# Second attention: a third of the key-tile pairs masked on GpSimd behind the exponential, value products two pairs behind, six probability buffers

## The chip, the cores and the metric

One Trainium2 chip, eight cores. Cores 0 to 3 work on the first batch entry, cores 4 to 7 on the second; every core computes the whole layer stack for its batch entry up to the last stages and writes 64 of the 256 rows. No core waits for another. The metric is the device time of the slowest core in microseconds, as the median over runs.

Engines are named as the profile does: PE (TensorE matmul), PEld (its weight load), DVE (VectorE), ACT (ScalarE), POOL (GpSimd), SP (SyncE, which issues most DMAs).

## The reference, cut to what matters

Six sublayers on x of shape (2, 256, 256): a cross attention with relative bias, a selective scan, a gated mix, a second cross attention with a mask, a decayed running mean (WKV), and a quantized gated feed-forward. Each adds to x. The change is in the fourth:

```
Q = ln(x) @ Wq.T + bq;  K = ctx @ Wk.T + bk;  V = ctx @ Wv.T + bv      # ctx: 4096 keys, 16 heads of 16
energy = Q K^T / sqrt(16)
energy = where(mask == 0, -1e20, energy)
attention = softmax(energy, axis=-1)
x = x + (attention @ V) @ Wo.T + bo
```

The mask is one 256 x 4096 array, the same for all heads.

## The kernel before, in words

**Steps and pairs.** Both attentions share their code (L = 0 or 1). An attention has 8 steps (k) of two heads each (SH = 2). Keys lie on the partitions: 32 key tiles of 128, taken in 16 pairs (i) in a step. For a pair PE computes the transposed scores into two PSUM banks (`at_pe_scores`, line 708: four matmuls of 256 columns), ACT takes the exponential of 128 x 1024 scores into one of four buffers in SBUF (`at_act_step`, line 875), and PE multiplies with the values, a row of ones among them for the sum (`at_pe_values`, line 725: four matmuls of 17 x 256, float32, shown as eight records). Even pairs use banks 0 and 1, odd ones 2 and 3, so the scores of pair i+2 wait for the exponential of pair i.

**Row maxima ahead.** Beside this, PE computes the scores of a later step in the other layout (queries on partitions, line 675, 512 keys, 32 "units" a step), and DVE takes their maximum with the mask added (`at_dve_unit`, line 772). The maxima are split in three bfloat16 parts by five tiny DVE instructions (`at_dve_top`, lines 819 to 829) and enter the score matmul as three more contraction rows. In steps 0 to 5 and most of 6 there are units of later steps to do; behind that there are none.

**The mask in the second attention.** Six of the sixteen pairs of a step (`ACT_MASKS`) get it from ACT, which writes the mask (0 or -1e20) into the two banks behind the exponential of pair i-2 (line 883); the score matmuls then add to it. The other ten get it from PE: an identity matmul of 512 columns for each of the two tiles (`at_pe_mask`, line 691).

**The order.** Every engine works through its program in order; semaphores tie them. In a step there are eight half-steps j of two pairs. PE's order in one is: a unit, the scores of pair 2j+2, the value product of pair 2j, a unit, the scores of pair 2j+3, two units, the value product of pair 2j+1 (`at_pe_step`; in j = 0 both value products stand at the end). DVE's order: the four units, then in six of eight half-steps one small instruction of the next sublayer (`tm_dve_beside`: in steps 1 to 4 the exponents of the decayed mean; in step 0 parts of the queries; at two places of steps 6 and 7 a chain of nine, `tm_dve_decay`). `at_dve_out` adds the two halves of a step's result once ACT has copied one of them (`at_act_out`).

**Around it.** GpSimd works through: the scan's inputs, the layer norm's power (line 479), selection matrices for the first queries (`q_pool`), again the power, the rounding of the three feed-forward weights (`wq_pool`, nine instructions of 128 x 2048), and nothing more until the last norms. The mask, an int32 array, was turned into 0 and -1e20 in bfloat16 by GpSimd during the first attention (line 1381): one copy by queries (`masks`), one by keys (`maskTs`). Between the scan and the second attention lies the mix (`mix_dve`, `mix_pe`, `mix_act`). PE runs `keep_busy`, matmuls whose result nobody reads, where it would be idle.

Of the kernel before, what the change touches and what calls it, by code (L numbers as in the profile page):

```python
# [7 lines left out]
F32 = mybir.dt.float32  # L8
# [73 lines left out]
ACT_MASKS = (4, 6, 8, 10, 12, 14)  # L82
# [46 lines left out]
def build(nc, A, out):  # L129
    ctx = ExitStack()  # L130
    with ctx:
# [24 lines left out]
        onesf = sb("onesf", [128, 128], F32)  # L156
        bcself = sb("bcself", [96, 32], F32)
# [26 lines left out]
        OT = OTf[:, 0:NG * R].rearrange("p (g r) -> p g r", g=NG)  # L184

# [508 lines left out]
        def at_pe_scores(e, L, k, i):  # L694
# [7 lines left out]
            for p in range(2):  # L702
                t, bank = tile_at(L, 2 * i + p), 2 * (i % 2) + p
                if L == 1 and i not in ACT_MASKS and (k or i >= 2):
                    at_pe_mask(e, t, bank)
                for a in range(SH):
                    q = (SH * k + a) * R
                    m = e.matmul(PS[:, bank, a * T:a * T + T], Kz[b][0:KROWS, h0 + a, t * 128:t * 128 + 128],  # L708
                                 Qz[0:KROWS, q:q + T], start=(L == 0), stop=True, skip_group_check=True)
            m.then_inc(sem("at_scores"), 1)  # L710

        def at_pe_values(e, L, k, i):
# [82 lines left out]
        def at_dve_step(e, L, k):  # L795

            for j in range(PT // 2):
# [3 lines left out]
                for part in range(2):  # L801
# [7 lines left out]
                    if j == 0 and part == 0 and k and L:  # L809
                        at_dve_out(e, L, k - 1)  # L810
# [47 lines left out]
        def at_act_step(e, L, k):  # L858

            for i in range(PT):  # L860
# [3 lines left out]
                e.wait_ge(sem("at_pv"), at_count(L, k, PT, i + 1))  # L864
# [8 lines left out]
                if L == 0 and i % 2 and i < 2 * BIASED:  # L873
                    e.wait_ge(sem("at_biased"), at_count(0, k, BIASED, i // 2 + 1))
                e.activation(probs(i), PS[:, 2 * (i % 2):2 * (i % 2) + 2, :].rearrange("p a n -> p (a n)"), ACT.Exp)\  # L875
                    .then_inc(sem("at_exp"), 1)
                if i == L and k:
# [54 lines left out]
        def at_pe(e, L):  # L932
# [10 lines left out]
            if L:  # L943

                for t in range(4):
# [177 lines left out]
        def ssm_pe(e):  # L1123
# [22 lines left out]
            m.then_inc(sem("ssm_bcps"), 1)  # L1146
# [30 lines left out]
            for n in range(NS):  # L1177
# [12 lines left out]
            y_sum(NS - 1)  # L1190
            keep_busy(e, 4)
# [8 lines left out]
        def ssm_act(e):  # L1200
# [21 lines left out]
            e.activation(tmp, tmp2, ACT.Ln, bias=1.0).then_inc(sem("ssm_ln"), 1)  # L1222
# [27 lines left out]
            for n in range(NS):  # L1250
# [7 lines left out]
                for t in turn(n):  # L1258
                    kv_act_mid(e, 1, *t)
                    kv_act_values(e, 1, *t)  # L1260

# [30 lines left out]
        def ssm_dve(e):  # L1292
# [22 lines left out]
            e.wait_ge(sem("ssm_bcps"), 1)  # L1315
# [8 lines left out]
            e.wait_ge(sem("ssm_ln"), 1)  # L1324
# [42 lines left out]
            proj_dve(e, "ssm", 2)  # L1367

# [161 lines left out]
        def tm_pe(e):  # L1530
# [3 lines left out]
            for w, bank, name in ((wval1, 2, "tm_v"), (wrec1, 4, "tm_r")):  # L1534
                for m_ in range(2):
# [3 lines left out]
                    m.then_inc(sem(name), 1)  # L1539
# [561 lines left out]
```

## Time and profile before

| | us |
|---|---|
| three runs | 760.91, 772.49, 804.65 |
| median | 772.49 |
| span of the profiled execution (core 1, the slowest) | 761.7 |
| spans of the eight cores | 740.1 to 761.7 |
| PE, DVE, ACT, POOL busy | 689.9, 545.3, 440.7, 161.8 |
| second attention, from its first scores to its last value product | about 496 to 726 |
| granted clock there | 0.99 |

The profile gives the span of its execution, from the first to the last instruction of the slowest core, and no time of its own beside it; the fastest of the three runs, 760.91, lies 0.8 under that span. A time from the profile is thus compared with the span. Busy time counts an engine as busy while an instruction is in it; PE's matmuls overlap each other, so what one costs is read from the distance of the starts, not from its length.

### The profile page before, as it was taken

What the parts mean: (1) busy time and instruction counts of PE and PEld (TensorE: products, weight loads), DVE (VectorE), ACT (ScalarE), POOL (GpSimd) and SP (SyncE); (2) the same over time, 40 slices, a digit from 0 to 9 for tenths busy, and PEclk for the clock granted to TensorE, in tenths of its full rate; (3) what the DMA queues carried; (4) which work ended last, traced back from release to release, by engine and by line L of the source; (5) the groups of instructions that cost most, each with busy time, mean ns of one, the idle gap of its engine ahead of it and who ended that gap; (6) DMA issues with size and microseconds to landing.
All of it is one profiled execution on the core that took longest, in us unless ns stands there. A gap on an engine that the chain in (4) does not pass through costs nothing.

```text
span 761.7 us, 12769 instructions; the slowest of 8 cores (740.1 to 761.7 us)
## 1 busy us (share of the span) xinstructions
PE 689.9 (91%) x4690; PEld 328.0 (43%) x4690; DVE 545.3 (72%) x1263; ACT 440.7 (58%) x631; POOL 161.8 (21%) x127
## 2 busy tenths in 40 slices
PE   6859999998998999989888896799999999999986
PEld 3536534443443444555544352144444444444552
DVE  4226489985985994157999958978888877777355
ACT  1424346664664667438656413177877877978821
POOL 1312107005405430006666510530000000000000
PEclk9969979998997999999999998589999999999999
DMA  8997984596796310143663499871770770010000
GB/s 261 227 215 146 211 217 179 82 167 198 113 166 186 108 30 1 49 136 104 192 196 120 140 156 234 153 152 32 118 109 1 113 128 1 1 43 1 1 1 3
DMA packets 54905, 89.33 MB, mean 117 GB/s; under 512 B 5212, under 2 KB 30812, under 8 KB 54284
## 3 DMA queue, kind: packets, MB, share of 16 engines
q1 hardware_dynamic: 54364, 87.77, 50.9%
q8 instruction: 37, 0.61, 0.4%
q10 hardware_dynamic: 480, 0.76, 0.3%
q14 instruction: 24, 0.20, 0.1%
HBM read 68.30 MB, written 20.21 MB: 116 GB/s over the span
## 4 chain that ended last, share of the span: by engine, by line
PE 57%; DMA 14%; DVE 12%; issue 7%; SPq 5%; ACT 3%; POOL 0%; DVEq 0%; POOLq 0%; ACTq 0%
PE PS L725 16%; PE PS L675 14%; PE PS L708 14%; DMA Tz<-bias_vectors 5%; PE PS L691 4%; DMA Pz<-in_w_up 3%; SPq L623 3%; DVE Tz L1341 3%; DVE OT L1361 2%; DMA v_ones<-Pz 2%; DMA Kz<-k_parts 2%; DVE Vz L1349 1%; PE PS L1131 1%; ACT Pz L875 1%; DVE Kz L1349 1%
## 5 line engine op out<-in xcount | busy, mean ns | idle before, releaser
L875 ACT ACTIVATE Pz<-PS 128x1024 f32<-128x1024 f32 x256 | 257.7, 1020 | 90.4 <-PE PS L708 69.7
L675 PE MATMUL PS<-Kz,Qz 96*128 96x512 bf16 x512 | 188.1, 406 | 26.9 <-DMA Kz<-k_parts 12.6
L772 DVE CUSTOM_DVE_ANT_0 Pz<-PS,Tz 128x512 bf16<-128x512 f32 x256 | 167.2, 688 | 40.9 <-PE PS L675 36.5
L708 PE MATMUL PS<-Qz,Kz 99*128 99x256 bf16 x1024 | 172.0, 279 | 5.5 <-ACT Pz L875 4.4
L725 PE MATMUL PS<-Pz,Vz 128*17 128x256 f32 x2048 | 162.0, 390 | 0.1
L769 DVE TENSOR_REDUCE mx<-PS 128x1 f32<-128x512 f32 x224 | 143.5, 684 | 17.8 <-PE PS L675 17.1
L708 PEld LDWEIGHTS PS<-Qz,Kz 99*128 99x128 bf16 x1024 | 99.1, 100 | 74.5 <-issue 12.9
L675 PEld LDWEIGHTS PS<-Kz,Qz 96*128 96x128 bf16 x512 | 48.8, 99 | 145.8 <-issue 64.4
L1381 POOL TENSOR_SCALAR Tz<-Pz 128x1024 bf16<-128x1024 int32 x16 | 58.1, 3629 | 118.3 <-DMA Pz<-in_mask_pieces 117.5
L725 PEld LDWEIGHTS PS<-Pz,Vz 128*17 128x17 f32 x2048 | 38.2, 96 | 69.3 <-issue 56.3
L433 POOL TENSOR_TENSOR Pz<-Pz 128x512 bf16<-128x512 f32 x32 | 37.1, 1159 | 117.0 <-ACT Pz L418 117.0
L691 PE MATMUL PS<-Tz,identb 128*128 128x512 bf16 x160 | 61.8, 390 | 0.0
L479 POOL TENSOR_TENSOR rstd<-vare,nhalf 128x2 f32<-128x2 f32 x5 | 3.5, 705 | 258.5 <-DVE vare L463 258.5
L883 ACT ACTIVATE PS<-Tz 128x1024 f32<-128x1024 bf16 x48 | 49.3, 1028 | 1.5
L485 PE MATMUL PS<-identb 128*128 128x512 bf16 x148 | 40.2, 410 | 5.4 <-DVE identb L1916 5.4
L418 ACT ACTIVATE Pz<-Pz 128x512 bf16<-128x512 f32 x32 | 20.1, 629 | 38.8 <-DVE Pz L428 26.2
L426 DVE TENSOR_TENSOR Pz<-PS,Pz 128x512 f32<-128x512 f32 x16 | 11.1, 691 | 35.6 <-ACT Pz L391 31.5
L766 DVE CUSTOM_DVE_ANT_0 Pz<-PS,Tz 128x512 bf16<-128x512 f32 x32 | 22.0, 686 | 16.2 <-PE PS L675 8.6
L363 PE MATMUL PS<-Tz,Pz 128*128 128x512 f32 x64 | 31.6, 623 | 0.2 <-DVE Pz L426 0.2
L835 ACT ACTIVATE Qz<-PS 3x512 bf16<-3x512 f32 x16 | 9.4, 590 | 37.7 <-PE PS L685 37.6
L381 PE MATMUL PS<-Pz,Tz 128*128 128x256 f32 x128 | 30.6, 385 | 0.0
L363 PE MATMUL PS<-Pz,Kz 128*128 128x512 f32 x64 | 30.2, 594 | 0.0
(233 smaller groups left out, 725.4 us busy)
## 6 DMA issues: line engine op xcount, KB each, us to landing
k_parts<-Pz SPq DMA_DIRECT2D x32, 384.0 KB, 5.4
Kz<-k_parts SPq DMA_DIRECT2D x32, 384.0 KB, 9.1
Kz<-k_parts SPq DMA_DIRECT2D x96, 128.0 KB, 9.8
Pz<-in_mask_pieces SPq DMA_DIRECT2D x16, 512.0 KB, 5.4
Vz<-v_ones SPq DMA_DIRECT2D x24, 272.0 KB, 11.5
Tz<-bias_vectors SPq DMA_DIRECT2D x4, 1280.0 KB, 14.8
v_ones<-Pz SPq DMA_DIRECT2D x8, 544.0 KB, 4.4
Tz<-in_ctxT SPq DMA_DIRECT2D x4, 1024.0 KB, 14.4
```

Of the source, the lines that this page charges most:

```text
L363: i_ = e.matmul(PS[:, 4 + p, :], wk[L][:, k, half * 128:half * 128 + 128], ctxb(L, c)[:, k, :], start=(k == 0), stop=(k == KC - 1))
L433: e.tensor_tensor(kb(L, m % 2, p, 2), kres(L, p), kb(L, m % 2, p, 1), ALU.subtract)\
L485: e.matmul(PS[:, bank, :].rearrange("p (a n) -> p a n", n=128), identb[:, :], identb[:, :].unsqueeze(1).broadcast_to([128, 4, 128]), start ...
L675: e.matmul(PS[:, EARLY[u % 4] if early else unit_bank(L, k, u), :], Qz[0:ROWS, o:o + 128], Kz[b][0:ROWS, h0 + a, c * CH:c * CH + CH], star ...
L691: e.matmul(PS[:, bank, :].rearrange("p (h t) -> p h t", h=SH), identb[:, :], maskTs[:, t:t + 1, :].broadcast_to([128, SH, T]), start=True, ...
L708: m = e.matmul(PS[:, bank, a * T:a * T + T], Kz[b][0:KROWS, h0 + a, t * 128:t * 128 + 128], Qz[0:KROWS, q:q + T], start=(L == 0), stop=Tru ...
L725: m = e.matmul(PS[32 * n:32 * n + VW, 6, 0:T], Vz[:, b, o:o + VW], probs(i)[:, n * T:n * T + T], start=(i == 0), stop=(i == PT - 1), skip_ ...
L769: e.tensor_reduce(to, ps, AX.X, ALU.max).then_inc(sem("at_seen"), 1)
L772: e.tensor_tensor_reduce(junk[:, u % 3, :], ps, masks[:, tt, c * CH:c * CH + CH], 1.0, LOWEST, ALU.add, ALU.max, to).then_inc(sem("at_seen ...
L875: e.activation(probs(i), PS[:, 2 * (i % 2):2 * (i % 2) + 2, :].rearrange("p a n -> p (a n)"), ACT.Exp)\
L883: e.activation(PS[:, 2 * (i % 2):2 * (i % 2) + 2, :].rearrange("p a (h t) -> p a h t", h=SH), maskTs[:, t:t + 2, :].unsqueeze(2).broadcast ...
L1381: e.tensor_scalar(maskall[:, p * 1024:p * 1024 + 1024], maski[p % 2], 0.0, MASKED, ALU.is_equal, ALU.mult).then_inc(sem("mask_done"), 1)
```

## The change

In the second attention, of the sixteen pairs of a step six are now masked by ACT as before (`ACT_MASKS`, other pairs), four by PE (`PE_MASKS`), and six (`POOL_MASKS`) not at all before the exponential: GpSimd takes the exponentials' minimum with 2^60 and multiplies them with 0 or 1 in place (`at_pool_min`, two instructions of 128 x 1024). So that this also holds where a row of the mask has only zeros (then all keys count alike), the zero is 2^-60 in such a row: PE counts the mask's rows in the scan's last two rounds in place of some `keep_busy`, ACT copies the counts, and GpSimd makes `mfull` of them and turns the twelve tiles concerned of `maskTs` into factors (`mask_pool_least`, two instructions for a pair, four pairs ahead of the norm that follows the mix, two behind it). The value products come two pairs later and two pairs at a time (`LAG`), from a ring of six buffers (`RING`; the fifth lies in the second half of `OT`, the sixth in a new tensor). `at_dve_out` and `at_act_out` move from pair 1 to pair 3. The rounding of the third feed-forward weight is spread between GpSimd's masks in step 0. Some semaphores are merged.

```diff
-ACT_MASKS = (4, 6, 8, 10, 12, 14)
+ACT_MASKS = (3, 5, 7, 10, 13, 15)
+PE_MASKS = (1, 4, 9, 11)
+POOL_MASKS = (0, 2, 6, 8, 12, 14)
+
+RING = (4, 6)
+LAG = (0, 2)
...
+        def probs_of(L, n):
+
+            m = n % RING[L]
+            if m == 4:
+                return OTf[:, FI:2 * FI]
+            return extra[:, :] if m == 5 else probs(m)
...
-                if L == 1 and i not in ACT_MASKS and (k or i >= 2):
+                if L == 1 and i in PE_MASKS and (k or i >= 2):
                     at_pe_mask(e, t, bank)
...
             e.wait_ge(sem("at_exp"), at_count(L, k, PT, i + 3))
+            if L == 1 and i in POOL_MASKS:
+                e.wait_ge(sem("at_min"), 2 * at_count(0, k, len(POOL_MASKS), POOL_MASKS.index(i) + 1))
...
-                    if j or part:
+                    if LAG[L]:
+                        if part:
+                            for i in (2 * j, 2 * j + 1):
+                                n = PT * k + i - LAG[L]
+                                if n >= 0:
+                                    at_pe_values(e, L, n // PT, n % PT)
+                    elif j or part:
...
+            if k == STEPS - 1:
+                for i in range(PT - LAG[L], PT):
+                    at_pe_values(e, L, k, i)
...
-                    if j == 0 and part == 0 and k and L:
+                    if j == 1 and part == 0 and k and L:
                         at_dve_out(e, L, k - 1)
...
-                e.wait_ge(sem("at_pv"), at_count(L, k, PT, i + 1))
+                e.wait_ge(sem("at_pv"), at_count(L, k, PT, i + 5 - RING[L]))
+                if i == RING[1] - 2 and k == 0 and L == 1:
+                    e.wait_ge(sem("wq_done"), 1)
...
-                if i == L and k:
+                if i == 3 * L and k:
                     at_act_out(e, L, k - 1)
...
-                    keep_busy(e, 12 if n < NS - 1 else 6)
+                    if n == NS - 2:
+                        e.wait_ge(sem("mask_done"), 16)
+                    half = NT // 2 * (n - NS + 2)
+                    mask_pe_count(e, range(half, half + NT // 2))
...
+        def at_pool_min(e, k, i):
+
+            e.wait_ge(sem("at_exp"), at_count(1, k, PT, i + 3))
+            pr = probs_of(1, PT * k + i)
+            e.tensor_scalar(pr, pr, HIGHEST, None, ALU.min).then_inc(sem("at_min"), 1)
+            e.wait_ge(sem("at_min"), at_count(0, k, 2 * len(POOL_MASKS), 2 * POOL_MASKS.index(i) + 1))
+            pr = pr.rearrange("p (a h t) -> p a h t", a=2, h=SH)
+            e.tensor_tensor(pr, pr, maskTs[:, 2 * i:2 * i + 2, :].unsqueeze(2).broadcast_to([128, 2, SH, T]), ALU.mult)\
+                .then_inc(sem("at_min"), 1)
+
+        def at_pool(e):
+
+            wq_pool(e, 0)
+            wq_pool(e, 1)
+            for k in range(STEPS):
+                for i in POOL_MASKS:
+                    at_pool_min(e, k, i)
+                    if k == 0 and i in (2, 6, 8):
+                        wq_pool_part(e, 2, (2, 6, 8).index(i))
...
+        def mask_pool_least(e, these):
+
+            e.wait_ge(sem("mask_least"), 1)
+            for i in these:
+                of = maskTs[:, 2 * i:2 * i + 2, :]
+                e.tensor_scalar(of, of, 0.0, None, ALU.is_equal).then_inc(sem("mask_least"), 1)
+                e.wait_ge(sem("mask_least"), 2 * POOL_MASKS.index(i) + 2)
+                e.tensor_tensor(of, of, mfull[:, :].unsqueeze(1).broadcast_to([128, 2, T]), ALU.add)\
+                    .then_inc(sem("mask_least"), 1)
...
             ln_pool(pool, 2)
+            mask_pool_full(pool)
             q_pool(pool)
+            mask_pool_least(pool, POOL_MASKS[:4])
             ln_pool(pool, 3)
-            wq_pool(pool)
+            mask_pool_least(pool, POOL_MASKS[4:])
+            at_pool(pool)
             ln_pool(pool, 4)
```

**PE, half-step j = 2 of step 0** (scores of pairs 6 and 7). Before: line 675 a unit, 708 scores, 691 mask, 725 value products.

```order
L675 MATMUL PS<-Kz,Qz 128x512
L708 MATMUL PS<-Qz,Kz 128x256 x4
L725 MATMUL PS<-Pz,Vz 17x256 x4
L675 MATMUL PS<-Kz,Qz 128x512 x2
L691 MATMUL PS<-Tz,identb 128x512
L708 MATMUL PS<-Qz,Kz 128x256 x2
L691 MATMUL PS<-Tz,identb 128x512
L708 MATMUL PS<-Qz,Kz 128x256 x2
L675 MATMUL PS<-Kz,Qz 128x512 x2
L725 MATMUL PS<-Pz,Vz 17x256 x4
```

The same half-step in the changed kernel (units are line 693 there, scores 726, value products 746):

```order
L693 MATMUL PS<-Kz,Qz 128x512
L726 MATMUL PS<-Qz,Kz 128x256 x4
L693 MATMUL PS<-Kz,Qz 128x512 x2
L726 MATMUL PS<-Qz,Kz 128x256 x4
L693 MATMUL PS<-Kz,Qz 128x512 x2
L746 MATMUL PS<-Pz,Vz 17x256 x8
```

The two mask matmuls are gone, and the two value products stand together at the end; they are those of pairs 2 and 3, where before they were those of 4 and 5.

**POOL, from the scan's norm to the norm behind the mix.** Before (479 the norm's power, 553 to 560 `q_pool`, 1629 the rounding):

```order
L479 TENSOR_TENSOR rstd<-vare,nhalf 128x2
L553 MEMSET Pz 128x576
L557 COPY Pz<-identb 128x3x16
L560 COPY Pz<-identb 128x16 x3
L557 COPY Pz<-identb 128x3x16
L560 COPY Pz<-identb 128x16 x3
L479 TENSOR_TENSOR rstd<-vare,nhalf 128x2
L1629 TENSOR_SCALAR OT<-OT,fsc 128x2048
```

Changed (1445 `mfull`, 1453 and 1455 `mask_pool_least`, of which four pairs stand ahead of the second power):

```order
L497 TENSOR_TENSOR rstd<-vare,nhalf 128x2
L1445 TENSOR_SCALAR mfull<-Qz 128x256
L571 MEMSET Pz 128x576
L575 COPY Pz<-identb 128x3x16
L578 COPY Pz<-identb 128x16 x3
L575 COPY Pz<-identb 128x3x16
L578 COPY Pz<-identb 128x16 x3
L1453 TENSOR_SCALAR Tz<-Tz 128x512
L1455 TENSOR_TENSOR Tz<-Tz,mfull 128x512
```

Nine instructions have come between the two powers.

**POOL in step 0 of the attention**, changed (1411 the minimum, 1414 the product, 1719 to 1725 the third weight's rounding); before, nothing of the kind stood there:

```order
L1411 TENSOR_SCALAR Pz<-Pz 128x1024
L1414 TENSOR_TENSOR Pz<-Pz,Tz 128x1024
L1719 TENSOR_SCALAR Pz<-Pz,fsc 128x2048
L1411 TENSOR_SCALAR Pz<-Pz 128x1024
L1414 TENSOR_TENSOR Pz<-Pz,Tz 128x1024
L1722 TENSOR_SCALAR Pz<-Pz 128x2048
L1411 TENSOR_SCALAR Pz<-Pz 128x1024
L1414 TENSOR_TENSOR Pz<-Pz,Tz 128x1024
L1725 TENSOR_SCALAR Tz<-Pz 128x2048
```

GpSimd has 48 such pairs of instructions in the eight steps.

## Rows read from the trace of the kernel before

**Rows 1.** Steps 0, 2, 6: us; PE, PEld, DVE, ACT, POOL busy; clock, DMA share, GB/s:

```profile
502.03:531.86 29.83, 29.83 (x257) 12.95 (x260) 25.43 (x85) 22.87 (x25) 0.56 (x1) 1.00 0.31 79
...
560.84:589.81 28.97, 28.97 (x252) 12.58 (x256) 24.16 (x77) 22.93 (x25) 0.00 (x0) 1.00 0.19 26
...
676.49:702.07 25.58, 25.41 (x234) 10.90 (x233) 18.31 (x53) 22.23 (x24) 0.00 (x0) 1.00 0.03 12
```

**Rows 2.** Waits between 495 and 725: total us, times, longest:

```profile
ACT Pz L875 <- PE PS L708: 35.4, 55, 1.5
...
DVE Pz L772 <- PE PS L675: 33.5, 73, 1.4
```

**Rows 3.** Timeline, PE in one half-step of step 2: start, us, engine, line:

```profile
563.38 0.38 PE L691 MATMUL PS<-Tz,identb 128*128 128x512 bf16 x1
...
563.60 0.38 PE L708 MATMUL PS<-Qz,Kz 99*128 99x256 bf16 x2
...
564.25 0.59 PE L675 MATMUL PS<-Kz,Qz 96*128 96x512 bf16 x2
...
564.78 0.62 PE L725 MATMUL PS<-Pz,Vz 128*17 128x256 f32 x8
...
565.34 0.39 PE L675 MATMUL PS<-Kz,Qz 96*128 96x512 bf16 x1
```

**Rows 4.** Timeline, PE, two value products together, and what follows:

```profile
560.84 1.06 PE L725 MATMUL PS<-Pz,Vz 128*17 128x256 f32 x16
...
561.83 0.39 PE L675 MATMUL PS<-Kz,Qz 96*128 96x512 bf16 x1
```

**Rows 5.** Timeline, ACT in the last step, two exponentials in a row:

```profile
703.32 1.92 ACT L875 ACTIVATE Pz<-PS 128x1024 f32<-128x1024 f32 x2
```

**Rows 6.** Timeline, DVE, the unit behind a small instruction of line 1482:

```profile
566.69 0.69 DVE L772 CUSTOM_DVE_ANT_0 Pz<-PS,Tz 128x512 bf16<-128x512 f32 x1 [0.22 <-DVE Pz L1482]
```

**Rows 7.** Groups of POOL by line and shape: busy us, mean ns, idle before:

```profile
L1381 POOL TENSOR_SCALAR Tz<-Pz 128x1024 bf16<-128x1024 int32 x16 | 58.1, 3629 | 118.3 <-DMA Pz<-in_mask_pieces 117.5
...
L1275 POOL TENSOR_TENSOR Kz<-Kz,Qz 128x512 f32<-128x512 f32 x16 | 20.0, 1267 | 0.0
...
L1631 POOL TENSOR_SCALAR Pz<-Pz 128x2048 f32<-128x2048 f32 x2 | 3.8, 1897 | 0.2
```

**Rows 8.** Timeline, then durations ns min/median/max of lines 823, 1341, 772:

```profile
486.90 1.90 POOL L1631 TENSOR_SCALAR OT<-OT 128x2048 f32<-128x2048 f32 x1
...
487.41 1.41 DVE L823 CAST mparts<-mneg 128x4 bf16<-128x4 f32 x1
...
L823 DVE CAST mparts<-mneg x16: 170/170/1407, 97.2 to 692.5; 128x4 bf16<-128x4 f32 x16
...
L1341 DVE TENSOR_TENSOR Tz<-Tz,OT x15: 692/1481/1485, 358.7 to 436.7; 128x512 f32<-128x512 f32 x15
...
L772 DVE CUSTOM_DVE_ANT_0 Pz<-PS,Tz x256: 662/687/693, 464.5 to 691.5; 128x512 bf16<-128x512 f32 x128
```

**Rows 9.** Timeline, DVE and PE in the last step:

```profile
701.30 0.41 DVE L856 TENSOR_TENSOR OT<-OT,PS 64x256 f32<-64x256 f32 x1 [2.87 <-ACT OT L850]
...
707.15 0.29 DVE L1069 COPY Tz<-zr 128x256 f32<-128x256 f32 x1
...
708.48 0.61 PE L1031 MATMUL PS<-identf,Tz 128*128 128x128 f32 x4
```

**Rows 10.** Timeline, the last exponential and the last value product:

```profile
721.77 1.02 ACT L875 ACTIVATE Pz<-PS 128x1024 f32<-128x1024 f32 x1 [0.51 <-PE PS L708]
...
725.03 0.63 PE L725 MATMUL PS<-Pz,Vz 128*17 128x256 f32 x8
```

**Rows 11.** Timeline between scan and attention: DVE's and POOL's mix, PE's weights' sums:

```profile
447.66 1.66 DVE L1395 SCALAR_TENSOR_TENSOR Vz<-xnT,cols,Vz 128x255 f32<-128x255 f32 x4
...
456.84 0.69 POOL L479 TENSOR_TENSOR rstd<-vare,nhalf 128x2 f32<-128x2 f32 x1 [10.33 <-DVE vare L463]
...
476.54 0.59 PE L1640 MATMUL PS<-fsc,onesf 128*128 128x1 f32 x2 [2.03 <-ACT Tz L1623]
```

More of the change, by code:

```diff
@@ L708, in at_pe_scores @@
                     m = e.matmul(PS[:, bank, a * T:a * T + T], Kz[b][0:KROWS, h0 + a, t * 128:t * 128 + 128],
-                                 Qz[0:KROWS, q:q + T], start=(L == 0), stop=True, skip_group_check=True)
+                                 Qz[0:KROWS, q:q + T], start=(L == 0 or i in POOL_MASKS and a == 0), stop=True,
+                                 skip_group_check=True)
             m.then_inc(sem("at_scores"), 1)
@@ L943, in at_pe @@
             if L:
-                for t in range(4):
+                for t in (2, 3):
                     at_pe_mask(e, t, t)
@@ L1221, in ssm_act @@
             e.wait_ge(sem("ssm_abs"), 2)
[L1222 removed]
+            e.activation(tmp, tmp2, ACT.Ln, bias=1.0).then_inc(sem("ssm_abs"), 1)
             table_of(e, ACT.Exp)
@@ L1367, in ssm_dve, with mask_pe_count, mask_act_count, mask_pool_full @@
             proj_dve(e, "ssm", 2)
+        def at_pool_min(e, k, i):
[14 more added lines that the diff above has]
+                        wq_pool_part(e, 2, (2, 6, 8).index(i))
+        mcount = Qf[:, 3840:4096]
+        def mask_pe_count(e, tiles):
+            for t in tiles:
+                m = e.matmul(PS[:, 6, 0:T], onesb[:, :], maskTs[:, t, :], start=(t == 0), stop=(t == NT - 1),
+                             skip_group_check=True)
+            if NT - 1 in tiles:
+                m.then_inc(sem("mask_count"), 1)
+        def mask_act_count(e):
+            e.wait_ge(sem("mask_count"), 1)
+            e.activation(mcount, PS[:, 6, 0:T], ACT.Identity).then_inc(sem("mask_counted"), 1)
+        def mask_pool_full(e):
+            e.wait_ge(sem("mask_counted"), 1)
+            e.tensor_scalar(mfull[:, :], mcount, -ONE_MASKED * (S - 0.5), 1.0 / HIGHEST, ALU.is_lt, ALU.mult)\
+                .then_inc(sem("mask_least"), 1)
[6 more added lines that the diff above has]
+                e.tensor_tensor(of, of, mfull[:, :].unsqueeze(1).broadcast_to([128, 2, T]), ALU.add)\
+                    .then_inc(sem("mask_least"), 1)
         def mask_load(e, p):
@@ L1533, in tm_pe @@
             e.wait_ge(sem("ld_mid"), 16 * (5 + 3))
-            for w, bank, name in ((wval1, 2, "tm_v"), (wrec1, 4, "tm_r")):
+            for w, bank in ((wval1, 2), (wrec1, 4)):
                 for m_ in range(2):
@@ L1623, in wq_act, with wq_pool_part @@
                 e.activation(to, wst[j], ACT.Abs, accum_out=wsum[:, j:j + 1]).then_inc(sem("wq_sum"), 1)
-        def wq_pool(e):
-            for j in range(3):
+        def wq_pool_part(e, j, part):
+            w = wst[j]
+            if part == 0:
                 e.wait_ge(sem("wq_scale"), j + 1)
-                w = wst[j]
                 e.tensor_scalar(w, w, wscale[:, j:j + 1], ROUND, ALU.mult, ALU.add).then_inc(sem("wq_round"), 1)
+            elif part == 1:
                 e.wait_ge(sem("wq_round"), 2 * j + 1)
                 e.tensor_scalar(w, w, -ROUND, 1.0, ALU.add, ALU.mult).then_inc(sem("wq_round"), 1)
+            else:
                 e.wait_ge(sem("wq_round"), 2 * j + 2)
@@ L1634, in wq_pool @@
                     .then_inc(sem("wq_done"), 1)
+        def wq_pool(e, j):
+            for part in range(3):
+                wq_pool_part(e, j, part)
         def wq_pe(e, j):
```

45 lines of the change are left out of this document (27 added, 18 removed).

## The prediction

> **What bounds the kernel now.** I read the stage table first [rows 1]. In a full step of the second attention (step 2, 28.97 us) PE is busy for all of it, DVE for 24.16, ACT for 22.93, POOL for nothing, at the full granted clock. Then the waits [rows 2]: between 495 and 725 ACT waits 35.4 us and DVE 33.5 us, both for PE. So PE's own program sets the pace in steps 0 to 5 and the first five of the eight half-steps of step 6. Behind that no units are left: step 6 takes 25.58 us, and in step 7 ACT's instructions follow each other, 0.96 us each [rows 1, 5]. Time taken from PE counts only in the first part, 6.6 steps.
>
> **What PE saves.** PE's costs are distances of starts [rows 3]: a mask matmul 0.22 us (563.38 to 563.60); two units and the turn to value products 0.53 (564.25 to 564.78); a lone value product 0.56 (564.78 to 565.34). A unit at the pitch of the mask matmul, which has as many columns, is 0.22, so the turn costs 0.09. Two value products together take 0.99 [rows 4], and one turn. Masks: twenty matmuls a step become eight, 12 x 0.22 = 2.6 us. Value products: seven of eight half-steps (the first has them together already) go from 2 x 0.65 to 1.08, 7 x 0.22 = 1.5 us. PE's step falls from 28.9 to about 24.8. I use 25.0, since four half-steps have a PE mask pair (3.3 us) and four only 2.9, where ACT with three instructions of 0.96 needs as much [rows 5] and nothing is evened out over two banks a pair. Were everything else hidden, that is 3.9 us a step: 6 x 3.9 = 23.4, and 0.8 from step 6 (five half-steps of 0.45 are 2.2, of which ACT, busy for 22.23 of the 25.58 us, lets about a third through [rows 1]).
>
> **What GpSimd needs.** The trace has neither a float32 minimum of 128 x 1024 nor a product of that size. Nearest: one-input float32 of 128 x 2048, 1.90 us, so 0.95; two-input of 128 x 512, 1.27 us, so 2.5 [rows 7]. A pair is 3.45 and with the wait between them 3.55; six are 21 us of 25. The dearest row, an integer compare at 3.63 for 1024 columns, would make a pair 6.1 and a step 37, GpSimd then the bound; I take the float32 rows, as the operands are float32. The value product of a masked pair is issued behind three more exponentials and three units, some 5 us after its own exponential, so 3.55 is covered. The worst run is pairs 12, 14, 0, 2, a half-step apart (3.1 us): GpSimd falls 0.45 behind each time, 1.4 in all, still covered, barely. In step 0 three more instructions of 1.9 us lie between, and pairs 8 and 12 come 1 to 2 us late: 2 us.
>
> **What GpSimd does to DVE.** This is the term that decides. At 486.90 POOL starts an instruction of 1.90 us; DVE's cast of four columns, asked at 487.41, ends with it, 1.41 us where its median is 0.17; in the scan DVE's two-input addition, 0.69 alone, has a median of 1.48 [rows 8]. The 256 units themselves (scores in PSUM, mask in SBUF) never take over 0.693, beside POOL or not [rows 8]. So DVE's small instructions with operands in SBUF wait for the end of what GpSimd has begun. The Trainium skill states this (SBUF — State Buffer, "Who interferes with whom"): the shared port pair is an exclusive lock for the whole instruction, for a DVE instruction with two SBUF inputs or in a 2-port mode; by this rule, the trace agrees.
> DVE has 25.0 us of work in a step with six small instructions: 24.16 busy [rows 1] and 0.2 of settling behind most of them [rows 6]. That equals the new PE, so every wait w on one of them lengthens the step. Contending are six in steps 2 and 3, four each in 0, 1 and 4 (the rest are memsets or missing), none in 5. The five for the maxima lie behind pair 8, where GpSimd pauses; I cost them at nothing, at w each otherwise. Sum over steps against before, in us: steps 2 and 3, 2 x (25.0 + 6w - 28.9) = 12w - 7.8; steps 1 and 4, 2 x (24.4 + 4w - 28.9) = 8w - 9.0; step 0, 24.8 + 2 + 4w - 29.8 = 4w - 3.0; step 5, with PE at 25.3 beside four more instructions of ACT, -3.6; step 6, -0.8. Total 24w - 24.2.
> How large is w? Between 0 and a whole product, 2.5. DVE's small instruction comes when its four units are done, 2.46 us into the half-step; the product of the pair before ends 3.55 us behind its exponential, which is about 1.1 us later. Two of six places follow a pair without a GpSimd mask; of the other four every second finds GpSimd done, as the wait before it moved DVE back. So about 2.4 us in six: w = 0.4, total -14.6.
>
> **The last step.** `at_dve_out` now waits for the fourth exponential, two later. Behind it stands the chain of nine, then the reciprocal and its copy, then PE's spreading matmul, which PE reaches in half-step 2. Before: 701.30, 707.15, 708.48 [rows 9]; 1.0 us spare. Two exponentials cost 2 us and a mask 1; PE comes 0.5 later too, so PE is held 1.5 us, and ACT behind it. GpSimd's pair 2 is still in work when the chain begins: 2 us more. I take 3.5, between 1.5 and 8 (each of seven waits once).
>
> **The end.** Before, the last exponential ends at 722.8, the last value product starts at 725.03 [rows 10]. Now pair 14 goes to GpSimd behind pair 12, its product ends 2.9 us behind the last exponential, and two value products follow, to +4.0 in place of +2.9: 1.2 us.
>
> **The mix.** GpSimd had 10.33 us idle ahead of the norm [rows 11]. It gets `mfull` (0.3 to 0.9 us) and eight instructions of 128 x 512 bfloat16: additions at 1.27, compares between 0.5 and 1.8 [rows 7], 7 to 12 us. DVE's four two-input instructions at 447.66 and four later meet them; each can wait up to 1.3 us, and two or three of them lie on the path: 4 us, 0 to 6. PE waits 2.03 us at 476.54 for the weights' sums, which hang on a transfer issued ahead of all this, and takes that much back. I take 2. The counting matmuls in the scan (32 of 256 columns for 18 of 512) lie beside DVE's scan, which sets the pace there; nothing, unless the clock falls (up to 4).
>
> **Sum.** -14.6 + 3.5 + 1.2 + 2 = -8: 761.7 to 754 us. The profiled span is 0.8 above the fastest run shown and 11 below the median of the three, 772.49; I forecast against the span. 2%, about what can be told from no change, is 15 us.
>
> **Rivals.**
> *The full gain.* GpSimd's instructions find DVE's small ones elsewhere, w near 0, the mix hidden: -24.2 + 1.5 + 1.2 = -21.5, 740 us; with w = 0.25, 746. For it: 33.5 us of waiting in DVE now, so it is seldom late today. Against it: in rows 8 nearly every instruction that met GpSimd waited.
> *Slower: DVE becomes the bound.* Place: the small instruction at the end of a half-step in steps 0 to 4; price w each. The sum with the other terms is 24w - 17.5: it turns at w = 0.73 and is 2% slower from w = 1.35. At 1.6, the wait if the request falls mostly on the start of a product, with 8 rather than 6.7 for mix and last step, it is +22, 784 us. For it: 1.41 us of wait in rows 8. Against it: a wait moves DVE behind the product, and the next one is short. The rule named above would by itself allow all of a product as the wait; the row that bears on it is the 1.41 of a 1.90 us instruction.
> *GpSimd becomes the bound.* If the minimum or the product runs at twice the nearest row, six pairs take 37 us and each of eight steps with it: +8 a step, over 800 us. Against it: rows 7 for float32.
> *The change doesn't do what it says:* value products in twos may save nothing when they wait for GpSimd; 6.6 x 1.5 = 10 us less, +2, 764 us. Within no change.
>
> **How the numbers follow.** Forecast (w 0.3 to 0.8, or twos without gain), 747 to 765: 0.44. Full gain, under 747: 0.38. DVE the bound, over 765: 0.14, of which two thirds are over 2%. GpSimd the bound: 0.04. Time 754, its own range 747 to 765. The range reaches down to 737, the full gain with its last step unhindered, and up to 776, w = 1.3, and leaves out about 0.2. Faster by over 2% (under 747): 0.38. Slower by over 2% (over 777): 0.13. Within: 0.49.
>
> **What would show it.** In the changed profile: steps of about 25 to 27.5 us, the longest steps 2 and 3; the small DVE instructions there with medians above 0.42; groups of GpSimd at 0.95 and 2.5 us, 21 us a step; line 1455 beside longer mix instructions; the spreading matmul of step 7 waiting for DVE; the last value product 4 us behind the last exponential. Steps 2 and 3 as short as step 5 would say that the waits don't count. A GpSimd busy for whole steps, or PE waiting for it before line 746 outside step 0, would make the prediction wrong, and so would a granted clock under 1 in the steps.

## The result: 801.7 us, slower by 5 to 6%

The changed kernel took 801.7 us (median of 4 runs, 801.1 to 802.2). The kernel before, timed beside it, had 760.9 to 804.7. Its median there, 778.0, holds runs in which some cores were slowed: the ratios below leave such runs out, while the times are medians of all runs. The ratio is 1.058, 95% interval 1.054 to 1.063. I had said 754, with a range of 737 to 776 and 0.04 for the case that came: GpSimd the bound.

The changed kernel's page, its chain of waits and the groups of the new lines (line, engine, operation, names, shapes, count | busy us, mean ns of one | idle before):

```profile
PE 41%; DVE 17%; POOL 17%; issue 10%; DMA 6%; ACT 5%; SPq 3%; DVEq 0%; POOLq 0%; ACTq 0%
...
L746 PE MATMUL PS<-Pz,Vz 128*17 128x256 f32 x1712 | 132.1, 402 | 15.5 <-POOL Pz L1414 15.5
...
L1411 POOL TENSOR_SCALAR Pz<-Pz 128x1024 f32<-128x1024 f32 x33 | 92.3, 2796 | 12.8 <-ACT Pz L908 10.6
L1414 POOL TENSOR_TENSOR Pz<-Pz,Tz 128x1024 f32<-128x1024 f32 x33 | 70.7, 2143 | 2.7
```

GpSimd, which was not in the chain before, is 17% of it, and PE waits for it 15.5 us ahead of value products. Line 1411 is the minimum, 2.80 us where I had 0.95; line 1414 is the product, 2.14 where I had 2.5. A pair is 4.94, with two gaps of 0.09 some 5.1, and six of them 30.7 us a step. Four instructions of GpSimd in step 2 (start, us; under 0.1 us between them):

```profile
558.39 2.76 POOL L1411 TENSOR_SCALAR Pz<-Pz 128x1024 f32<-128x1024 f32 x1
561.23 2.13 POOL L1414 TENSOR_TENSOR Pz<-Pz,Tz 128x1024 f32<-128x1024 f32 x1
563.45 3.02 POOL L1411 TENSOR_SCALAR Pz<-Pz 128x1024 f32<-128x1024 f32 x1
566.55 2.13 POOL L1414 TENSOR_TENSOR Pz<-Pz,Tz 128x1024 f32<-128x1024 f32 x1
```

The stage table of steps 2, 4 and 6 (columns as in [rows 1]) answers to [rows 1]:

```profile
556.24:588.82 32.58, 27.59 (x236) 13.01 (x236) 29.05 (x79) 22.85 (x24) 29.41 (x12) 0.95 0.48 82
...
621.14:653.44 32.30, 27.48 (x236) 12.96 (x236) 28.77 (x76) 22.85 (x25) 29.12 (x12) 0.95 0.50 88
684.89:715.71 30.82, 25.91 (x231) 12.46 (x231) 22.20 (x68) 22.68 (x24) 29.05 (x13) 0.94 0.08 26
```

Each step lasts 30.8 to 32.6 us, with POOL at 29 in all of them and PE down to 26 to 28, at a granted clock of 0.95. What POOL does not work, it spends in the gaps between its instructions and waiting for exponentials, 17 us over eight steps; in step 2 it is one wait of 2.33 us. So a step of 32.6 us is GpSimd's 30.7 and some 2 us more; the run without VectorE's small instructions, below, loses most of these 2 us. In step 6 DVE has only 22.2 us of work and cannot be the bound, and the step still takes 30.8.

Where the time went, from the starts of the instruction that fills the step's extra rows on ACT (line 866, before line 835). Only the slowest core of each profile is compared, us:

| | start of step 0 | steps 0 to 6 | from step 7 to the end | span |
|---|---|---|---|---|
| before | 495.4 | 199.9 | 66.4 | 761.7 |
| changed | 492.6 | 223.1 (+23.2) | 84.7 (+18.3) | 800.4 |

In the last step the second half of the loss is found. The spreading matmul, which in [rows 9] had 1.0 us to spare, waits 4.44 us for the reciprocal's copy. The value products behind it run at half the clock (granted 0.50): sixteen take 1.84 us to the start of what follows, where [rows 4] has 0.99. The last ones wait for GpSimd's last pair:

```profile
737.68 1.22 PE L1064 MATMUL PS<-identf,Tz 128*128 128x128 f32 x4 [4.44 <-DVE Tz L1102]
738.83 1.91 PE L746 MATMUL PS<-Pz,Vz 128*17 128x256 f32 x16
...
761.27 1.91 PE L746 MATMUL PS<-Pz,Vz 128*17 128x256 f32 x16 [2.84 <-POOL Pz L1414]
```

### The profile page after: what moved, and what is told of

The parts are those of the page before. It is cut to its first block, busy times and chain, and to the rows that moved or that the text cites. A ratio compares the mean times of both kernels' runs of the same rounds, so it can differ in the third digit from the quotient of the medians.

```text
span 800.4 us, 12749 instructions; the slowest of 8 cores (790.0 to 800.4 us)
## 1 busy us (share of the span) xinstructions
PE 685.3 (86%) x4608; PEld 338.9 (42%) x4608; DVE 576.5 (72%) x1264; ACT 439.3 (55%) x632; POOL 417.6 (52%) x236
## 4 chain that ended last, share of the span: by engine, by line
PE 41%; DVE 17%; POOL 17%; issue 10%; DMA 6%; ACT 5%; SPq 3%; DVEq 0%; POOLq 0%; ACTq 0%
PE PS L746 11%; PE PS L693 10%; PE PS L726 9%; POOL Pz L1411 6%; POOL Pz L1414 4%; DVE Tz L1379 3%; ACT Pz L908 2%; DVE Pz L803 2%; DVE OT L1399 2%; DMA Tz<-bias_vectors 2%; POOL OT L1411 2%; DMA k_parts<-Pz 2%; SPq L641 2%; POOL OT L1414 2%; PE PS L503 1%
## 5 line engine op out<-in xcount | busy, mean ns | idle before, releaser
L908 ACT ACTIVATE Pz<-PS 128x1024 f32<-128x1024 f32 x214 | 212.7, 1021 | 96.5 <-PE PS L726 75.1
L693 PE MATMUL PS<-Kz,Qz 96*128 96x512 bf16 x512 | 192.5, 411 | 40.5 <-DVE mx L803 20.6
L803 DVE CUSTOM_DVE_ANT_0 Pz<-PS,Tz 128x512 bf16<-128x512 f32 x256 | 166.9, 687 | 41.5 <-PE PS L693 37.5
L726 PE MATMUL PS<-Qz,Kz 99*128 99x256 bf16 x1024 | 168.7, 285 | 7.8 <-ACT Pz L908 5.1
L746 PE MATMUL PS<-Pz,Vz 128*17 128x256 f32 x1712 | 132.1, 402 | 15.5 <-POOL Pz L1414 15.5
L726 PEld LDWEIGHTS PS<-Qz,Kz 99*128 99x128 bf16 x1024 | 99.2, 101 | 75.9 <-issue 27.5
L1411 POOL TENSOR_SCALAR Pz<-Pz 128x1024 f32<-128x1024 f32 x33 | 92.3, 2796 | 12.8 <-ACT Pz L908 10.6
L1414 POOL TENSOR_TENSOR Pz<-Pz,Tz 128x1024 f32<-128x1024 f32 x33 | 70.7, 2143 | 2.7
L1411 POOL TENSOR_SCALAR OT<-OT 128x1024 f32<-128x1024 f32 x15 | 41.9, 2793 | 7.5 <-ACT OT L908 6.5
L503 PE MATMUL PS<-identb 128*128 128x512 bf16 x130 | 36.8, 420 | 4.5 <-DVE identb L2016 4.5
L1414 POOL TENSOR_TENSOR OT<-OT,Tz 128x1024 f32<-128x1024 f32 x15 | 32.2, 2146 | 1.2
L381 PE MATMUL PS<-Tz,Pz 128*128 128x512 f32 x64 | 31.6, 624 | 0.2 <-DVE Pz L444 0.2
```

What stands on the lines that cost most here:

```text
L381: i_ = e.matmul(PS[:, 4 + p, :], wk[L][:, k, half * 128:half * 128 + 128], ctxb(L, c)[:, k, :], start=(k == 0), stop=(k == KC - 1))
L503: e.matmul(PS[:, bank, :].rearrange("p (a n) -> p a n", n=128), identb[:, :], identb[:, :].unsqueeze(1).broadcast_to([128, 4, 128]), start ...
L693: e.matmul(PS[:, EARLY[u % 4] if early else unit_bank(L, k, u), :], Qz[0:ROWS, o:o + 128], Kz[b][0:ROWS, h0 + a, c * CH:c * CH + CH], star ...
L803: e.tensor_tensor_reduce(junk[:, u % 3, :], ps, masks[:, tt, c * CH:c * CH + CH], 1.0, LOWEST, ALU.add, ALU.max, to).then_inc(sem("at_seen ...
L908: e.activation(probs_of(L, PT * k + i), PS[:, 2 * (i % 2):2 * (i % 2) + 2, :].rearrange("p a n -> p (a n)"), ACT.Exp).then_inc(sem("at_exp ...
L1411: e.tensor_scalar(pr, pr, HIGHEST, None, ALU.min).then_inc(sem("at_min"), 1)
```

## The experiments

Theory A: GpSimd is the bound, because its minimum takes three times what I read for it; VectorE's waits come second. Its main rival B: VectorE's waits for GpSimd are the bound, and the long minimum only makes them longer. Later the question was what is left once GpSimd is not the bound. Runs of one group below shared their runs of the kernel before.

### What an instruction of GpSimd costs

A kernel of one core and nothing else: sixteen forms on GpSimd, each three times in a row, on 128 x 1024 (one on 128 x 256).

> One core; GpSimd alone, one instruction after another, three of each form. It computes nothing of the reference. Form theory: a TENSOR_SCALAR with one operation and no second takes about 2.8 us for 128 x 1024 float32 whatever the operation, one with a second arithmetic operation 0.95. Operation theory: a minimum takes 2.8 us with or without a second operation, a multiplication 0.95 with or without. Conversion theory for compares: the int32 input, not the compare, makes 3.6 us.

The timeline's line for one of each; in order: minimum alone; minimum, then maximum; multiply alone; minimum, then multiply; compare, then multiply on float32, and the same on integers; the product of two inputs.

```profile
4.95 2.77 POOL L60 TENSOR_SCALAR ya<-ya 128x1024 f32<-128x1024 f32 x1
...
13.49 1.04 POOL L60 TENSOR_SCALAR ya<-ya 128x1024 f32<-128x1024 f32 x1
...
22.57 2.77 POOL L60 TENSOR_SCALAR ya<-ya 128x1024 f32<-128x1024 f32 x1
...
28.80 3.64 POOL L60 TENSOR_SCALAR ya<-ya 128x1024 f32<-128x1024 f32 x1
...
59.63 3.63 POOL L60 TENSOR_SCALAR ya<-ya 128x1024 f32<-128x1024 f32 x1
...
70.76 3.63 POOL L60 TENSOR_SCALAR hc<-ib 128x1024 bf16<-128x1024 int32 x1
...
88.72 2.12 POOL L74 TENSOR_TENSOR ya<-ya,hb 128x1024 f32<-128x1024 f32 x1
```

(A compare then a multiply on 256 columns took 1.07. Multiply then add took 1.04 as well, on float32 and from integers to bfloat16.) None of the three theories holds as it stands. Where a form was measured on more than one type, the type made no difference: a compare and a multiply take 3.63 on bfloat16, float32 and integers, and a compare alone on bfloat16 takes the 2.77 of the other single operations on float32. What matters is which operations stand in the instruction. Any one operation alone takes 2.77 (minimum, maximum, add, multiply, compare). Minimum then maximum and multiply then add take 1.04; add then multiply ran as fast in line 1631 of the kernel before [rows 7]. Other pairs (minimum then multiply, minimum then add, maximum then minimum, compare then multiply) take 3.63. So the row that I took, 1.90 for 2048 columns, was of an instruction with two operations, while the change's minimum has one, and one operation is dearer than the right two. All TENSOR_SCALAR instructions of GpSimd in the kernel before have two; its line 1633, a minimum then a maximum, takes 1.89 us for 2048 columns there.

### The short minimum, and VectorE's small instructions

```
-  e.tensor_scalar(pr, pr, HIGHEST, None, ALU.min)
+  e.tensor_scalar(pr, pr, HIGHEST, 0.0, ALU.min, ALU.max)
```

The probabilities are not negative, so the result is the same.

> The changed kernel with one edit: the minimum gets a second operation, a maximum with 0, which changes no value. Theory A (GpSimd's pair of instructions, 5.05 us, is the bound, through the one-operation minimum): the minimum falls to 0.95 us, a pair to 3.2, steps to 25 to 27.5 us, time 750 to 765 us. Theory B (GpSimd's hold on VectorE's small instructions is the bound): 785 to 800. Theory C (a minimum is slow in every form): 801, the minimum still 2.8.

784.2 us, ratio 1.025 (1.015 to 1.034): above theory A's 750 to 765, and at the edge of theory B's 785 to 800. The minimum fell to 1.06 us on average and GpSimd to 19.3 us of a step. It was idle 80.6 us ahead of minima over the eight steps, waiting for exponentials: it is no longer the bound, and some 20 us are gone. What is left is not a gain, though. Step 1 and step 2:

```profile
525.50:554.60 29.10, 25.73 (x236) 12.28 (x236) 26.92 (x77) 22.73 (x24) 19.28 (x12) 1.00 0.40 63
554.60:588.50 33.90, 29.04 (x236) 13.10 (x236) 29.58 (x77) 22.70 (x25) 19.32 (x12) 0.90 0.47 74
```

DVE has 29.58 us in step 2, where [rows 1] has 24.16 for the same instructions. PE takes 29.04 for matmuls that took 25.73 in step 1, at a granted clock of 0.90: behind a wait of 1.75 us for DVE its matmuls stand 0.43 us apart instead of 0.22 for some 2 us.

The other half of the question, in the same group: the changed kernel as it is (long minimum), with the small VectorE instructions of steps 1 to 4 (`tm_dve_exponents`) left out but for two, so that the output is no longer the reference's.

> The changed kernel, with VectorE's small instructions beside steps 1 to 4 (the exponents of the decayed mean) left out, all but two. Theory A (GpSimd's 5.05 us a pair is the bound): over 795 us, since GpSimd's work is the same. Theory B (the waits of these instructions for GpSimd are the bound): steps 1 to 4 about 25 to 27 us, time under 785.

804.9 us, ratio 1.050 (1.040 to 1.060), against 1.058 (1.054 to 1.063): no gain that the ratios can tell. Rival B falls. In the profile steps 1 to 4 take 30.4 to 31.2 us instead of 32.1 to 32.6, that is, GpSimd's own 30.7, with DVE, ACT and PE all well under it. Step 2:

```profile
565.20:595.50 30.30, 25.45 (x236) 12.44 (x236) 24.03 (x71) 22.76 (x24) 29.29 (x13) 1.00 0.53 84
```

While the minimum is long, GpSimd sets the step, and VectorE's small instructions add 1 to 2 us to it. And both edits together:

> The changed kernel with the minimum in the form that took 1.04 us (minimum, then maximum with 0), and with VectorE's small exponent instructions of steps 1 to 4 left out (the output is then not the reference's). Against the run with the short minimum alone, 784 us and steps of 29 to 34 us there. Theory A, VectorE's small instructions wait out GpSimd's work and make VectorE the bound of those steps: they fall to 25 to 26.5 us and the time to 760 to 770. Theory B, the waits do not count and what holds the steps is elsewhere (the order of the work behind the exponentials, TensorE's clock): steps of 28 us or more, and 778 or more.

773.6 us, ratio 1.010 (1.006 to 1.014), against 1.025 with those instructions in. Step 2:

```profile
558.50:585.80 27.30, 25.38 (x236) 12.29 (x236) 24.42 (x71) 22.71 (x25) 19.03 (x12) 1.00 0.59 95
```

PE's 25.38 is close to the 25.0 that I had worked out, but the step is 27.3, neither theory's number. (Leaving the exponents out takes away their own work too, about 2.7 us of step 2, and not only their waits.) The 2 us that are left stand in the chain that makes the parts of the row maxima: its last two instructions meet the minimum and the product of pair 12, in steps 1 to 5 alike.

```profile
582.04 1.04 POOL L1411 TENSOR_SCALAR Pz<-Pz 128x1024 f32<-128x1024 f32 x1 [2.98 <-ACT Pz L908]
...
582.14 0.96 DVE L858 CAST mparts<-mres 128x4 bf16<-128x4 f32 x1
...
583.16 2.12 POOL L1414 TENSOR_TENSOR Pz<-Pz,Tz 128x1024 f32<-128x1024 f32 x1
...
583.62 1.68 DVE L860 TENSOR_TENSOR mparts<-mres,mparts 128x4 bf16<-128x4 f32 x1
...
585.36 0.39 PE L703 MATMUL PS<-identb,mparts 128*3 128x128 bf16 x4 [1.60 <-DVE mparts L860]
```

They take 0.17 and 0.16 us alone. PE waits 1.60 us for their result.

### What the twos are worth alone

GpSimd masks nothing; its six pairs go to TensorE (`POOL_MASKS = ()`). All else is as in the change, but that the third weight's rounding stands ahead of step 0.

> The changed kernel without GpSimd's masks: those six pairs get theirs from TensorE, so only the later value products, in twos, and the six buffers are left of the change. By the term of the prediction, 1.5 us a step over 6.6 steps: 10 us under the kernel before, ratio 0.987. If products in twos save nothing: ratio 1.00. If later products cost at the end or for the buffers: over 1.00.

758.1 us, ratio 0.990 (0.983 to 0.997). A step is PE's alone:

```profile
547.60:575.40 27.80, 27.72 (x249) 13.63 (x248) 24.14 (x76) 22.78 (x25) 0.00 (x0) 1.00 0.60 98
```

27.8 against 28.9: 1.1 us a step where I had 1.5. This half of the change is a small gain, and the half with GpSimd turns it into a loss. Moving the second decay chain of VectorE out of the last step as well:

```
-  ((STEPS - 2, OWN), (STEPS - 1, 1))[c]
+  ((STEPS - 2, OWN), (STEPS - 2, OWN + 1))[c]
```

> No mask on GpSimd, the value products in twos (as in the run at 758), and the second decay chain of VectorE moved out of the last step into the one before it. Theory A, that chain stands ahead of VectorE's last work and the last step gets 1 to 3 us shorter: 755 to 757. Theory B, it is covered: 757 to 759.

755.2 us, ratio 0.992 (0.987 to 0.996). From step 7 to the end it took 66.3 us, against 69.5 in the profile of the run before it, 3 us; in the ratios it can't be told apart.

### The price of GpSimd's work beside VectorE, with nobody waiting for it

The kernel before, with a minimum (short form) and a product on tiles that nobody reads, six times a step, begun by the same exponentials as in the change.

> The kernel before, with GpSimd set to work beside it in all seven steps of the second attention: six times a step a minimum (short form) and a product of 128x1024 on tiles that nobody reads, begun when the same exponentials are done as in the changed kernel. Nothing waits for them, so they cost only through what they hold up. Theory A, GpSimd's work makes VectorE's small instructions wait, and VectorE has some 4 us to spare in a step of the kernel before: the small instructions lengthen to 0.6 to 2 us in the trace, and the ratio is 1.00 to 1.03. Theory B, no hold: the small instructions keep their lengths and the ratio is 1.00. Theory C, the tiles' traffic slows every engine: long instructions of ScalarE and VectorE lengthen too.

789.2 us, ratio 1.024 (1.016 to 1.031). Nothing depends on this work, and yet steps 0 to 6 take 215.2 us instead of 199.9, and the stretch from step 7 to the end 74.3 instead of 66.4. VectorE's small instructions lengthened, units and exponentials did not (durations ns min/median/max, first and last start):

```profile
L1490 DVE TENSOR_TENSOR_SCAN Pz<-Tz,Pz x2: 1562/1570/1577, 537.1 to 557.6; 128x256 f32<-128x256 f32 x2
...
L1499 DVE TENSOR_TENSOR Pz<-Pz x4: 419/1118/1300, 569.3 to 634.1; 128x256 f32<-128x256 f32 x4
...
L773 DVE CUSTOM_DVE_ANT_0 Pz<-PS,Tz x256: 662/686/693, 457.0 to 700.8; 128x512 bf16<-128x512 f32 x128
...
L876 ACT ACTIVATE Pz<-PS x256: 1005/1024/1032, 100.4 to 739.4; 128x1024 f32<-128x1024 f32 x128
```

So theory A of this run holds in the mechanism: a lock on VectorE's small instructions, not slower memory for all. The scan is 0.75 and the two-input instruction 0.42 without GpSimd. By the rule of the Trainium skill (SBUF — State Buffer, "Who interferes with whom"), a VectorE instruction with two SBUF inputs contends with a GpSimd instruction that reads SBUF; the scan and the two-input instruction of this trace agree.

### Where in the step GpSimd works

Two pairs a step on GpSimd, the short minimum, TensorE eight pairs, the mask tiles behind the norm, the decay chains early:

```
+ACT_MASKS = (3, 5, 7, 9, 13, 15)
+PE_MASKS = (0, 1, 2, 4, 6, 8, 11, 14)
+POOL_MASKS = (10, 12)
```

> The changed kernel with the short form of the minimum, two pairs of a step on GpSimd instead of six (TensorE masks eight), the two mask tiles made behind the norm, and the two decay chains of the last step moved into the step before it. By the run with the value products in twos and no mask on GpSimd (758): minus 4 pairs... two pairs less on TensorE are 4 matmuls of 0.22 in each of 7 steps, minus 6; the last step's wait for the decay gone, minus 2; VectorE's waits for GpSimd, a third of those of six pairs, plus 2. Theory A: 750 to 754, ratio 0.98. Theory B, the waits on VectorE cost as much with two pairs as the matmuls gain: 757 to 762.

777.1 us, ratio 1.011 (1.005 to 1.018): a miss for both theories. GpSimd works 6.3 us a step, and yet steps 1 to 3 take 31.6. The timeline at the end of step 2 tells why:

```profile
575.56 2.13 POOL L1414 TENSOR_TENSOR Pz<-Pz,Tz 128x1024 f32<-128x1024 f32 x1
...
576.01 1.82 DVE L1568 TENSOR_SCALAR Pz<-Pz,cols 128x256 f32<-128x256 f32 x1
...
578.89 2.13 POOL L1414 TENSOR_TENSOR Pz<-Pz,Tz 128x1024 f32<-128x1024 f32 x1
...
579.35 1.69 DVE L856 TENSOR_TENSOR mres<-mneg,mparts 128x4 f32<-128x4 f32 x1
579.49 0.39 PE L693 MATMUL PS<-Kz,Qz 96*128 96x512 bf16 x1 [2.03 <-DVE mx L803]
...
581.71 0.61 PE L693 MATMUL PS<-Kz,Qz 96*128 96x512 bf16 x1 [0.84 <-DVE mx L803]
582.11 0.63 PE L709 MATMUL PS<-Tz,identb 128*128 128x512 bf16 x1
```

VectorE's 0.35 us instruction is asked at 576.01 and ends with GpSimd's product; its subtraction of four columns, 0.16 alone, takes 1.69 and ends with the next product. That one is in the chain of five (lines 850 to 860) that makes the parts of the row maxima. Units queue behind it, PE waits 2.03 and 0.84 us for their maxima, and its next matmuls stand 0.43 us apart. ACT waited up to 5.0 us there for the extra rows. Pairs 10 and 12 put GpSimd's work beside this chain.

So the same kernel with pairs 0 and 2 in their place (the third weight's rounding also moves, from ahead of step 0 to behind its two pairs):

> The run with two pairs of a step on GpSimd (777; pairs 10 and 12, its steps 1 to 3 took 31.6 us), now with pairs 0 and 2 instead, all else alike. GpSimd then works in the first 4 to 11 us of a step, and not while VectorE makes the row maxima's parts (five small instructions, four of them in a chain, at the end of each step) that the next step's scores wait for. Theory A, that chain's wait for GpSimd costs those steps: steps 1 to 3 fall to 27 to 28 us and the time to 750 to 758. Theory B, the price is GpSimd's work beside VectorE wherever it lies (the same number of instructions, the same microseconds): steps of 30 to 32 and 772 to 780.

762.1 us, ratio 1.000 (0.997 to 1.004) for the same amount of GpSimd's work, between the two theories: step 1 takes 27.0 us, as theory A had it, steps 2 to 4 still 28.6 to 30.1. And with four pairs, 0, 2, 4 and 6:

> As the run before it, with pairs 0, 2, 4 and 6 on GpSimd, so that it works in the first 4 to 18 us of each step, and TensorE masks six. Theory A (only the chain at the end of a step is dear, the exponents between the maxima have 3.7 us of VectorE's time to wait in): TensorE's step is 27.8 minus 4 x 0.44 = 26.0, three to four exponents wait up to 1.7 each, steps of 26.5 to 27.5, time 748 to 756. Theory B (price by the amount of GpSimd's work): 29 to 31 in steps 1 to 4, time 775 to 785.

772.4 us, ratio 1.013 (1.006 to 1.021), steps 1 to 4 at 32.4 to 33.7, where I had expected 26.5 to 27.5. VectorE's chain at the end was free (each at 0.16 to 0.18), but four of its exponents waited (1.96, 0.85, 1.85 and 0.77 us in step 2), and PE's clock fell to 0.81 in steps 1 and 2. The time lies between the theories and the steps above both; this is nearer to theory B, the price by amount. The last run had to tell whether the meetings or the amount make it. It is the kernel with pairs 0 and 2, with the exponents elsewhere: behind five other places of the step (`TM_AT = (1, 2, 2, 3, 4, 6)` for `(0, 1, 2, 3, 4, 7)`), same instructions on every engine.

> The run with pairs 0 and 2 of a step on GpSimd (762), with VectorE's six small exponent instructions of steps 1 to 4 put where GpSimd is idle: the two that stood beside its work (first and last in a step's six) go 5 us later and 4 us earlier. Same instructions on every engine. Theory A, what is left of GpSimd's price there is those two waiting for it (2.2 us for the scan, 0.5 for the other): steps 2 to 4, 28.6 to 30.1 us, fall to 27.0 to 27.5, time 756 to 759. Theory B, GpSimd's work slows these steps in some other way: 760 to 764.

762.0 us, ratio 0.991 (0.986 to 0.995), against 1.000 with them together. The runs that the ratio uses have a median of 759.6 us, between theory A's 756 to 759 and theory B's 760 to 764, so the time does not decide; the trace does. The scan at the same place of the program, of the run with pairs 0 and 2 and of this one:

```profile
554.50 2.22 DVE L1564 TENSOR_TENSOR_SCAN Pz<-Tz,Pz 128x256 f32<-128x256 f32 x1
```

```profile
551.85 0.75 DVE L1564 TENSOR_TENSOR_SCAN Pz<-Tz,Pz 128x256 f32<-128x256 f32 x1
```

and its step 2, full clock, PE never waiting:

```profile
549.50:576.60 27.10, 27.02 (x245) 13.18 (x244) 24.23 (x76) 22.76 (x25) 6.33 (x4) 1.00 0.60 96
```

Steps 1 to 5 take 27.0 to 27.4 us, as theory A had it, and 0.7 less than with the twos alone, where TensorE has four mask matmuls more (0.22 each). In these steps GpSimd's two pairs cost nothing, as no small instruction of VectorE meets them. That four pairs could be laid so was not tried. From step 7 to the end it takes 72.0 us, though, 6 more than without masks on GpSimd: in that step VectorE's decay chain still meets the two pairs (1.14, 2.10 and 1.65 us for instructions of 0.42, 0.29 and 0.43), and the gain of the steps is given back. It ties with the twos alone; both beat the kernel before by 1%, with intervals that only just leave out no change.

### The mix

The changed kernel with all mask tiles behind the norm:

> The changed kernel with all six mask tiles made by GpSimd behind the norm of the second attention, instead of four of them ahead of it. Theory A, the four tiles delay GpSimd's power in the norm by 3.4 us, and with it everything after: 798 to 799 us. Theory B, the norm has other work to wait for: 801 to 802. Theory C, the later tiles hold up the first pairs of step 0: 803 or more.

802.5 us, nearest to theory B's 801 to 802; but one of the four runs took 798.6, and the ratio, 1.044 (1.037 to 1.050), is lower than the change's 1.058, from another group of runs, so that A's 3 us can't be ruled out. The 3.37 us that VectorE waited for GpSimd's power in the norm of the changed kernel stand in its trace; whether they cost time stays open.

## The prediction, point by point

**PE's share: about right.** 25.0 us a step; 25.38 busy in the run with both edits. The twos were sized too high: 1.5 a step, 1.1 measured.

**GpSimd's need: the step that failed.** "I take the float32 rows, as the operands are float32" chose by type and number of inputs. The minimum, sized 0.95, took 2.80; the pair, sized 3.45, took 4.94. The dearest row, 3.63, was set aside as an integer row, and the lone-core run shows the same length on float32. The right row for a minimum with one operation was not in the trace at all, and then the bound from above should have kept a real chance. That row gave 37 us a step; the truth, between the rows, gives 30.7, enough to be over PE, DVE and ACT. The rival GpSimd becomes the bound was therefore the true one, by its own mechanism, with 0.04 of the chance. A step of the kernel before, 28.9 us, leaves 4.8 a pair: from there on all of the gain is gone. I should have asked how far the unknown price could rise before it decides, 1.36 times my 3.55. The rival's own sum had a slip as well: a minimum at twice its row gives 4.5 a pair and 27 us a step, and only the product at twice its row, which did not come, gives the 37 that I wrote for either. What came was a minimum at three times its row.

**DVE's waits: right mechanism, too small.** I took w = 0.4 for six instructions and nothing for the chain of the maxima. With the short minimum, where this term can be read, DVE was busy 5.4 us more in step 2 and 4.8 more in step 3 than without GpSimd. By the lengths of the single instructions against the run with the twos alone, the six exponents have 3.7 and 3.6 us of it, w = 0.6, and the chain 1.9 in each. "Every second finds GpSimd done" did not hold: four of the six were lengthened in both steps, two by 1.4 to 1.8 us and two by 0.2 to 0.4, where I had two of six waiting for about 1.1. The chain, costed "at nothing" as lying "behind pair 8, where GpSimd pauses", was not free: it reaches into pair 12 and costs nearly 2 us a step, half as much as all six exponents, and moving two pairs from 10 and 12 to 0 and 2 was worth 0.011 of the time (two groups, 1.011 and 1.000; which exponents meet GpSimd changes with it). Even with the right minimum, the change would have been slower, as the second rival said; w alone, 0.6 where that rival turns at 0.73, does not make it so, and the chain had no term.

**PE's clock: not in the sum.** I named a clock under 1 only as a sign. In the changed kernel it is 0.95 in the steps and with the short minimum 0.90 in step 2, there 3.3 us of PE's time. There a wait is paid twice, once as the wait and once in slower matmuls behind it. Not every wait is: behind the 1.60 us of the run with both edits the granted clock of the step stayed at 1.00.

**The last step: sized 3.5, range to 8.** PE waited 4.44 us, and the whole stretch from step 7 is 18.3 us longer; with the short minimum it is 7.7 longer (74.1). The place was right, but GpSimd's slow pairs and the half clock were not in it. How the 18.3 divide among them is not shown.

**The end and the mix: small.** The last value products waited 2.84 us for GpSimd. In the mix the compares took 1.5 to 1.7 us and the additions 1.15, within what I had; step 0 starts 2.8 us earlier than before (492.6 against 495.4), so that no loss shows there, and what the mix costs stays open within a few us.

Where the changed kernel's time went, as far as the runs show: the long minimum about 20 us (784.2 against 804.9 in one group, that one without small instructions); with the short minimum, VectorE's small exponents, their work and their waits, 1.5% of the time; GpSimd's work beside the end of the step, where the chain stands, about 1% for two pairs; and from step 7 on 6 to 8 us with the short minimum. Not tried: a last step whose decay chain keeps clear of GpSimd, which by my estimate would be worth 5.6 us to the last version, 72.0 less 66.4, if nothing else came late.

## What to carry to other kernels

Price a GpSimd instruction by a row with the same operations in it, in their order, and not by its shape and type; if there is none, measure it alone before anything is built on it, and work out the price at which it becomes the bound. GpSimd's work beside a busy VectorE is not free even if nobody waits for it: look where VectorE's small instructions stand in the step, above all those in a chain that the next step waits for, and lay GpSimd's work between them. When a change has two halves, time each alone; here one was worth 1% and the other cost almost 7%.

## What the runs showed of the hardware that I had not expected

- On GpSimd, 128 x 1024, one operation takes 2.77 us, some pairs of operations 1.04 (minimum then maximum, multiply then add) and others 3.63, on every type measured. The Trainium skill (GPSIMD Engine Reference, "4.1 Engine selection") calls one-input elementwise work roughly line-rate; here that holds for the 1.04 us forms (about 1 ns a column) and not for the others, and the measurement decides.
- Two inputs (2.12 us) are cheaper there than one input with one operation (2.77).
- An instruction of VectorE on four columns, 0.16 us, can take 1.69 beside a product of GpSimd.
- GpSimd's minimum itself lengthened now and then, from 2.76 to 3.02 in step 2.
